# Loads and maxima of the expert weights on another timetable in the fill and the first iterations of attention

## The chip, the cores and the metric

One core of a Trainium2 chip runs the whole program. The metric is the device time of one execution in microseconds (us). TensorE is called PE, VectorE DVE, ScalarE ACT, GpSimd POOL and SyncE SP; SP does nothing but issue DMAs, and ACT and POOL issue some too. L12 is line 12 of the kernel.

## The reference

A block of attention and then a block of eight experts, each with a norm before and after and a residual. x has 16 sequences of 512 tokens and a width of 256, in fp32; attention has 16 heads of 16. In the experts each token goes to the two of highest probability.

```python
x = x + layernorm(attn(layernorm(x)))       # inside attn: LN, qkv, softmax(q k / 4) v, W_out, + residual
h = layernorm(x)
probs = softmax(h @ router)                 # [tokens, 8]
w, idx = top_k(probs, 2);  w = softmax(w)
y = sum over the two experts e: w_e * ((silu(h @ gate[e]) * (h @ up[e])) @ down[e])
x = x + layernorm(y)
```

The kernel scales the expert weights by a power of two before it splits them into two fp16 halves. For that it needs the largest magnitude of the gate weights of all experts, of the up weights and of the down weights. Each of the three tensors is 4 MB.

## The kernel before

The program has a preparation (weights turned, constants), attention, experts and a final norm. Only attention is touched.

Attention works on one sequence an iteration, pipelined over iterations: `iterations` (L403) calls every engine's `body(b)` for b = -2, -1, 0, ... to B + 2, with B = 16. Each body has 16 steps s, and a step has 4 turns r. Work of sequence d stands in the body of iteration b = d - lag, and what falls outside 0 to B - 1 is left out. So b = -2 and b = -1 are the fill: the first has only the norm of sequence 0 on DVE, POOL and ACT; the second projects it to q and k in steps 1 to 12. Steps are written as (b, s). Each engine takes its instructions in the order written, and semaphores tie them together; nothing in this order is planned by a program.

In a full step PE forms four blocks of scores in the form that is used for the maximum (`sm`, L723), and DVE takes the maximum of each (`a_mx`, L1055). There are two `sm` banks, so PE can be two blocks ahead of DVE. PE also forms the same scores turned (`stp`, L731), from which ACT makes the exponentials (`probs`, L834), and adds the products with v (L701). `sm` runs half an iteration ahead: steps 8 to 15 of iteration b work on heads of sequence b + 1.

The operands of the next sequence come along a chain that is part of the change's working:
- z (normed input) is turned by PE (`zt`); ACT copies the high part (`z_hi`, L752), DVE subtracts to get the low part (`z_lo`, L884). In the fill at steps 1 and 2.
- PE projects it in four groups `qk` 0 to 3 (L32 to L34), ACT takes `qk_hi` (L755) and DVE `qk_lo` (L891), at steps 3, 4, 11 and 12 of DVE and ACT.
- SP writes each group to DRAM with six DMAs (`write_qk`, L418 to L427), two groups to a pair. When the pair has landed, SP reads it back stacked, `q_st` and `k_st` (`stack`, L438). `sm` waits for that at steps 8 (first pair) and 0 (second pair).
- The row of score maxima goes to DRAM (`mt_d<-a_mt`, L444) and back (`q_st<-mt_d`, L447), one after the other on SP, behind the stack load. `stp` waits for it.

SP's order in one body is: row 1, stack 3, write 0, write 1, stack 0, row 2, stack 1, row 3, write 2, write 3, stack 2, row 0. Each of these waits in place, so whatever is late holds all behind it.

Beside this work the weights are read for their maxima, in 12 loads of 1 MB, each of two DMAs of 512 KB that ACT issues (`load_w`, L796 to L801), into two buffers (`w_raw`). Load n (n of 2 or more) waits on ACT until maximum n - 2 is done, since it takes over that buffer. DVE forms the twelve maxima (L1048, one instruction of 128x2048 each) and waits for the load in place. Both are put at the start of a step by the two tables of L399 to L401: `w_loads` maps a step to the loads that ACT issues ahead of that step's exponentials, and `w_reduces` maps a step to the maxima that DVE forms ahead of that step's score maxima. All twelve are joined at (2, 15) (`partial_max`).

Of the kernel before, what the change touches and what calls it, by code (L numbers as in the profile page):

```python
# [274 lines left out]
def attention(nc, W, R, x, y_d, x2_d, xn2_d, table_d, sum_d, qk_d, mt_d, wm_d, router, w_src, w_max, cleared):  # L275
# [6 lines left out]
    with ExitStack() as ctx:  # L282
# [102 lines left out]
        def before(b, kind, i):  # L385

            at = [(k, j) for _, k, j, _ in USES].index((kind, i))
            for back in range(1, 4 * len(USES)):
# [3 lines left out]
                if BANK[k, j] == BANK[kind, i] and there(it, lag):  # L392
# [3 lines left out]

        w_loads = {(-2, 0): (0, 1), (-1, 4): (2, 3), (0, 7): (4, 5), (0, 12): (6, 7), (1, 5): (8, 9), (1, 12): (10, 11)}  # L399
        w_reduces = {(-1, 2): (0,), (-1, 4): (1,), (-1, 8): (2, 3), (0, 9): (4,), (0, 10): (5,), (0, 14): (6,),  # L400
                     (0, 15): (7,), (1, 7): (8,), (1, 8): (9,), (1, 14): (10,), (1, 15): (11,)}  # L401

        def iterations(eng, body):  # L403

# [1078 lines left out]
def build(nc, x, gamma, beta, w_qkv, b_qkv, w_out, b_out, router, w_gate, w_up, w_down, out):  # L1483
# [15 lines left out]
    with ExitStack() as outer:  # L1499
        def sb(name, shape, dt=F32):  # L1500
            return outer.enter_context(nc.sbuf_tensor(name, shape, dt))
        ident, neg_half = sb("ident", [P, P]), sb("neg_half", [P, 4])
        w_max = sb("w_max", [P, 12])
        place = sb("place", [P, E])
        w_src = [[w[e].rearrange("(c p) f -> p c f", p=P) for e in range(E)] for w in (w_gate, w_up, w_down)]
        cleared = outer.enter_context(nc.semaphore("cleared"))
        R = {"ident": ident, "neg_half": neg_half, "place": place,
             "w_scale": sb("w_scale", [P, 3]), "g_scale": sb("g_scale", [P, 1]), "u_scale": sb("u_scale", [P, 1]),
             "y_scale": sb("y_scale", [P, 1]), "y_scale2": sb("y_scale2", [P, 1]),
             "tile_e": sb("tile_e", [P, tiles_of(T)], I32), "tile_off": sb("tile_off", [P, tiles_of(T)], I32)}  # L1510
        weights, over = ExitStack(), ExitStack()
        with ExitStack() as ctx:
            W = shared(nc, ctx)
            W["ident"], W["neg_half"], W["place"] = ident, neg_half, place
            W.update(until_last_product(nc, over))
            prepare_weights(nc, W, x, w_qkv, b_qkv, w_out, b_out, gamma, beta, xn2_d, table_d, sum_d, cleared)
            over.close()
            for part in ("hi", "lo"):
                R[part] = weights.enter_context(nc.sbuf_tensor(f"we_{part}", [P, E * WE], F16, side="right"))
            attention(nc, W, R, x, y_d, x2_d, xn2_d, table_d, sum_d, qk_d, mt_d, wm_d, router, w_src, w_max, (cleared, 16 * clears(T)))  # L1520
        with ExitStack() as ctx:
            def sc(name, shape, dt=F32):
                return ctx.enter_context(nc.sbuf_tensor(name, shape, dt))
            R.update({"x2_ahead": sc("x2_ahead", [P, ahead(T), 4, 256]), "x2_ahead_in": ctx.enter_context(nc.semaphore("x2_ahead_in"))})
            experts(nc, R, table_d, xn2_d, sum_d, x2_d, T)
            weights.close()
            finish(nc, R, sum_d, out, T)
# [25 lines left out]
```

## Time and profile before

| | us |
|---|---|
| median of three runs | 2105.02 |
| lowest, highest | 2102.78, 2124.1 |
| the profiled execution, its own time | 2108.31 |
| its span in the trace | 2106.8 |

All times in the rows count from the start of this span. The page's totals are PE 1724.3 us busy (82%), DVE 1347.4 (64%), ACT 1042.8 (49%), POOL 878.8 (42%). These are shares over all stages. The fill of attention lasts from about 30 to 100 us, the full iterations follow with 76 to 87 us each up to about 1340, then come the experts. To read the rows below: in a timeline a row is the start, the duration, engine, line, operation and tiles of one instruction or of several in a row (x2); in brackets the engine's idle time ahead of it and what ended it. Of a row that joins several, the duration runs from the first's start to the last's end.

### The profile page before, as it was taken

The numbers are of one execution on the slowest core, as the hardware profiler recorded it, in microseconds if no ns is written. First come the engines' busy times: TensorE is split into PE (matmuls) and PEld (weight loads), VectorE is DVE, ScalarE is ACT, GpSimd is POOL, SyncE is SP. The second block draws the span as 40 slices with busy tenths as digits, with TensorE's granted clock in tenths as the row PEclk, the third lists the DMA queues.
The fourth block names the chain that finished last, engine by engine and source line by source line (L and its number), as shares of the span: only waits on it lengthen the run. The fifth ranks groups of instructions, "written<-read, shape, count | busy, mean of one in ns | idle before, by whom it ended". The sixth has DMA issues, their size and how long they took to land. (4 is left out here: it accounts for less than half of the span.)

```text
span 2106.8 us, 40516 instructions
## 1 busy us (share of the span) xinstructions
PE 1724.3 (82%) x11404; PEld 1074.3 (51%) x11404; DVE 1347.4 (64%) x2818; ACT 1042.8 (49%) x1877; POOL 878.8 (42%) x1104
## 2 busy tenths in 40 slices
PE   2578888889999898989889889712999999999940
PEld 1234344344444444444444444412888888888830
DVE  5566978888787887888888878453333333333338
ACT  1145555566566566566556556532444444444425
POOL 3001111243233333333324314574666666666648
PEclk9578889998898999899998889755999999999975
DMA  4545644555545545446446445153698676666748
GB/s 159 134 117 158 188 140 113 130 148 129 138 117 134 133 117 143 124 117 161 107 122 155 107 108 153 60 172 81 102 164 165 121 106 101 99 104 102 99 88 271
DMA packets 247660, 273.13 MB, mean 130 GB/s; under 512 B 121904, under 2 KB 185392, under 8 KB 247408
## 3 DMA queue, kind: packets, MB, share of 16 engines
q1 hardware_dynamic: 177024, 154.81, 31.2%
q0 software_dynamic: 45040, 87.33, 20.3%
q10 hardware_dynamic: 25472, 29.36, 4.3%
q8 instruction: 75, 1.23, 0.3%
q14 instruction: 49, 0.40, 0.1%
HBM read 138.91 MB, written 113.87 MB: 120 GB/s over the span
## 5 line engine op out<-in xcount | busy, mean ns | idle before, releaser
L834 ACT ACTIVATE probs<-stp 128x512 f32<-128x512 f32 x1024 | 572.6, 598 | 527.6 <-PE stp L731 523.4
L1055 DVE TENSOR_REDUCE a_mx<-sm 128x1 f32<-128x512 f32 x1024 | 680.4, 682 | 226.4 <-PE sm L723 224.1
L723 PE MATMUL sm<-k_st,q_st 48*128 48x512 f32 x1024 | 475.0, 518 | 119.9 <-DVE a_mx L1055 79.4
L731 PE MATMUL stp<-q_st,k_st 50*128 50x512 f32 x1024 | 464.9, 519 | 30.0 <-DMA q_st<-mt_d 27.5
L723 PEld LDWEIGHTS sm<-k_st,q_st 48*128 48x128 f32 x1024 | 189.9, 205 | 490.7 <-DVE a_mx L1055 303.6
L701 PE MATMUL cacc<-probs,v_aug 128*32 128x512 f32 x2048 | 312.6, 686 | 1.3 <-ACT probs L834 1.2
L1351 DVE SCALAR_TENSOR_TENSOR e_h<-ps_u,u_scale,e_sg 128x512 f32<-128x512 f32 x142 | 106.6, 750 | 312.0 <-PE ps_u L1271 310.1
L1241 POOL DMA_INDIRECT sum_d<-e_yw,e_pair x142 | 226.4, 1595 | 171.9 <-ACT e_yw L1325 142.1
L731 PEld LDWEIGHTS stp<-q_st,k_st 50*128 50x128 f32 x1024 | 185.5, 204 | 47.9 <-DMA q_st<-mt_d 18.5
L1269 PE MATMUL ps_g<-e_x_t,we_hi 128*128 128x256 f16 x568 | 155.6, 274 | 49.7 <-DMA e_x_t<-e_xg 49.4
L1314 ACT ACTIVATE e_sg<-ps_g,g_scale 128x512 f32<-128x512 f32 x142 | 97.5, 687 | 189.9 <-PE ps_g L1271 184.1
L501 POOL TENSOR_SCALAR a_rs<-a_st 128x4 f32<-128x4 f32 x48 | 12.0, 250 | 419.7 <-DVE a_st L851 418.5
L1230 POOL DMA_INDIRECT e_xg<-xn_d,e_pair x142 | 142.4, 1003 | 53.3 <-issue 43.0
L1270 PE MATMUL ps_g<-e_x_t,we_hi 128*128 128x256 f16 x568 | 155.4, 274 | 0.0
L1270 PE MATMUL ps_u<-e_x_t,we_hi 128*128 128x256 f16 x568 | 155.4, 274 | 0.0
L1271 PE MATMUL ps_u<-e_x_t,we_lo 128*128 128x256 f16 x568 | 155.4, 274 | 0.0
L1269 PE MATMUL ps_u<-e_x_t,we_hi 128*128 128x256 f16 x568 | 155.4, 274 | 0.0
L1271 PE MATMUL ps_g<-e_x_t,we_lo 128*128 128x256 f16 x568 | 155.4, 274 | 0.0
L1282 PE MATMUL ps_y<-we_hi,e_h_t 128*128 x568 | 154.8, 273 | 0.7 <-DVE e_h_t L1356 0.7
L1283 PE MATMUL ps_y<-we_hi,e_h_t 128*128 x568 | 154.8, 273 | 0.0
L1284 PE MATMUL ps_y<-we_lo,e_h_t 128*128 x568 | 154.8, 273 | 0.0
L543 POOL DMA_INDIRECT table_d<-pay,a_row_i x128 | 131.2, 1025 | 47.8 <-issue 33.8
(199 smaller groups left out, 2990.5 us busy)
## 6 DMA issues: line engine op xcount, KB each, us to landing
qk_d<-qk_hi SPq DMA_DIRECT2D x256, 128.0 KB, 2.4
q_st<-qk_d SPq DMA_DIRECT2D x128, 192.0 KB, 3.4
k_st<-qk_d SPq DMA_DIRECT2D x128, 192.0 KB, 4.4
qk_d<-qk_lo SPq DMA_DIRECT2D x128, 128.0 KB, 3.8
y_d<-a_y POOLq DMA_DIRECT2D x16, 512.0 KB, 4.7
a_xp<-in_L_attn_hidden_states POOLq DMA_DIRECT2D x16, 512.0 KB, 8.1
a_yp<-y_d POOLq DMA_DIRECT2D x16, 512.0 KB, 9.1
sum_d<-zeros SPq DMA_DIRECT2D x16, 512.0 KB, 4.1
```

Of the source, the lines that this page charges most:

```text
L701: last = te.matmul(cacc[32 * h:32 * h + 32, :], v_aug[:, jq, HG * gq + h, :], probs[:, jq % 2, h, :], start=(jq == 0), stop=(jq == 3), ski ...
L723: te.matmul(sm[r % 2][:], q_st[at:at + KR, ga, slot, t * P:(t + 1) * P], k_st[at:at + KR, ga, slot, :], start=True, stop=True).then_inc(sm ...
L731: te.matmul(stp[r % 2][:], k_st[at:at + KM, g, r // 2, j * P:(j + 1) * P], q_st[at:at + KM, g, r // 2, :], start=True, stop=True).then_inc ...
L834: sc.activation(probs[:, j % 2, r, :], stp[r % 2][:], ACT.Exp, scale=HD ** -0.5).then_inc(exp_done, 1)
L1055: ve.reduce_max(mx[:, ga % 2, row:row + 1], sm[r % 2][:], AX_X).then_inc(max_done[r % 2], 1)
L1241: pool.indirect_dma_start(sum_d, bass.IndirectOffsetOnAxis(ap=pair[:, k, s, 2:3], axis=0), yw[:, k % 4, s, :], None, compute_op=ALU.add).t ...
L1269: te.matmul(out, weight("hi", e, at, P), x_hi, start=(c == 0), stop=False)
L1270: te.matmul(out, weight("hi", e, at, P), x_lo, start=False, stop=False)
L1271: last = te.matmul(out, weight("lo", e, at, P), x_hi, start=False, stop=(c == 1))
L1282: te.matmul(out, hh_, weight("hi", e, at, 256), start=(c == 0), stop=False)
L1283: te.matmul(out, hl_, weight("hi", e, at, 256), start=False, stop=False)
L1284: last = te.matmul(out, hh_, weight("lo", e, at, 256), start=False, stop=(c == 3))
```

## The change

Both tables get other entries; the code that uses them and all the work stay. Twelve loads and twelve maxima are there as before, in the same order on the same engines. The table shows where each stands.

| loads | step before | after | maxima | step before | after |
|---|---|---|---|---|---|
| 0, 1 | (-2, 0) | (-2, 0) | 0; 1 | (-1, 2); (-1, 4) | (-1, 6); (-1, 7) |
| 2, 3 | (-1, 4) | (-1, 14) | 2; 3 | (-1, 8) both | (0, 3); (0, 4) |
| 4, 5 | (0, 7) | (0, 7) | 4; 5 | (0, 9); (0, 10) | (0, 10); (0, 11) |
| 6, 7 | (0, 12) | (0, 14) | 6; 7 | (0, 14); (0, 15) | (1, 2); (1, 3) |
| 8, 9 | (1, 5) | (1, 6) | 8; 9 | (1, 7); (1, 8) | (1, 9); (1, 10) |
| 10, 11 | (1, 12) | (1, 13) | 10; 11 | (1, 14); (1, 15) | (2, 1); (2, 2) |

```diff
-        w_loads = {(-2, 0): (0, 1), (-1, 4): (2, 3), (0, 7): (4, 5), (0, 12): (6, 7), (1, 5): (8, 9), (1, 12): (10, 11)}
-        w_reduces = {(-1, 2): (0,), (-1, 4): (1,), (-1, 8): (2, 3), (0, 9): (4,), (0, 10): (5,), (0, 14): (6,),
-                     (0, 15): (7,), (1, 7): (8,), (1, 8): (9,), (1, 14): (10,), (1, 15): (11,)}
+        w_loads = {(-2, 0): (0, 1), (-1, 14): (2, 3), (0, 7): (4, 5), (0, 14): (6, 7), (1, 6): (8, 9), (1, 13): (10, 11)}
+        w_reduces = {(-1, 6): (0,), (-1, 7): (1,), (0, 3): (2,), (0, 4): (3,), (0, 10): (4,), (0, 11): (5,), (1, 2): (6,),
+                     (1, 3): (7,), (1, 9): (8,), (1, 10): (9,), (2, 1): (10,), (2, 2): (11,)}
```

## Rows read from the trace of the kernel before

**Rows 1.** Busy time by stage: stretch, length, busy us and instructions by engine, PEclk, DMA, GB/s.
```profile
101.00:187.00 86.00, 68.03 (x320) 29.50 (x320) 59.24 (x100) 42.33 (x79) 8.36 (x11) 0.77 0.53 148
187.00:269.00 82.00, 68.37 (x367) 31.91 (x367) 67.03 (x127) 43.68 (x82) 10.16 (x14) 0.88 0.53 160
269.00:347.00 78.00, 66.89 (x388) 31.14 (x387) 61.65 (x132) 46.06 (x86) 14.78 (x18) 0.91 0.50 130
```

**Rows 2.** Timeline of PE, 60 to 204: start, us, work, count, [idle before <-releaser].
```profile
66.25 0.79 PE L723 MATMUL sm<-k_st,q_st 48*128 48x512 f32 x2 [18.14 <-DMA k_st<-qk_d]
...
144.27 0.80 PE L731 MATMUL stp<-q_st,k_st 50*128 50x512 f32 x2 [6.20 <-DMA q_st<-mt_d]
...
186.35 0.49 PE L723 MATMUL sm<-k_st,q_st 48*128 48x512 f32 x1 [3.38 <-DMA k_st<-qk_d]
...
203.15 0.47 PE L32 MATMUL misc<-z_hi,wq_hi 128*128 128x512 f32 x1 [1.23 <-DVE z_lo L884]
```

**Rows 3.** Timeline of DVE in the fill, 36 to 60.
```profile
39.67 2.27 DVE L1048 TENSOR_REDUCE w_max<-a_w_raw 128x1 f32<-128x2048 f32 x1
41.87 0.68 DVE L884 TENSOR_TENSOR z_lo<-misc,z_hi 128x512 fp32r<-128x512 f32 x1
...
51.26 0.75 DVE L891 SCALAR_TENSOR_TENSOR qk_lo<-misc,b_col,qk_hi 128x512 fp32r<-128x512 f32 x1 [1.96 <-ACT qk_hi L755]
```

**Rows 4.** Timeline of ACT and its DMA issues in the fill, 36 to 52.
```profile
39.29 0.60 ACT L752 ACTIVATE z_hi<-misc 128x512 fp32r<-128x512 f32 x1 [0.26 <-PE misc L633]
...
45.64 4.85 ACTq L800 DMA_DIRECT2D a_w_raw<-_L_ffn_kernel_gating_EDF  x4
50.54 0.69 ACT L755 ACTIVATE qk_hi<-misc,b_col 128x512 fp32r<-128x512 f32 x1 [4.22 <-issue]
```

**Rows 5.** Timeline of PE, last product of qk 1 in the fill.
```profile
47.53 0.58 PE L34 MATMUL misc<-z_hi,wq_lo 128*128 128x512 f32 x1
```

**Rows 6.** Timeline of SP's DMA issues in the fill, 44 to 64.
```profile
47.19 2.56 SPq L427 DMA_DIRECT2D qk_d<-qk_hi  x4
49.80 1.36 SPq L427 DMA_DIRECT2D qk_d<-qk_lo  x2
52.10 1.09 SPq L427 DMA_DIRECT2D qk_d<-qk_hi  x2
...
54.73 1.25 SPq L427 DMA_DIRECT2D qk_d<-qk_hi  x2
60.07 0.82 SPq L438 DMA_DIRECT2D q_st<-qk_d  x2
```

**Rows 7.** DMA issues: line, engine, count, KB each, median us to landing.
```profile
qk_d<-qk_hi SPq DMA_DIRECT2D x256, 128.0 KB, 2.4
...
a_w_raw<-in_L_ffn_kernel_up_EDF ACTq DMA_DIRECT2D x8, 512.0 KB, 7.5
```

**Rows 8.** Waits of SP's queue at the fill's end, 92 to 101: total, times, longest us.
```profile
SPq L447 <- DMA mt_d<-a_mt: 4.2, 1, 4.2
SPq L41 <- DMA qk_d<-qk_hi: 3.9, 1, 3.9
```

**Rows 9.** Waits of SP's queue at the end of iteration 0, 162 to 188.
```profile
SPq L41 <- DMA qk_d<-qk_hi: 7.5, 1, 7.5
SPq L447 <- DMA mt_d<-a_mt: 5.5, 1, 5.5
```

**Rows 10.** Timeline of all engines at the two ends, 81 to 83 and 162 to 164.
```profile
81.02 2.38 SPq L427 DMA_DIRECT2D qk_d<-qk_hi  x4
...
82.45 0.69 ACT L755 ACTIVATE qk_hi<-misc,b_col 128x512 fp32r<-128x512 f32 x1 [3.35 <-PE misc L34]
...
162.40 0.38 ACTq L800 DMA_DIRECT2D a_w_raw<-in_L_ffn_kernel_up_EDF  x1
...
163.17 1.09 SPq L427 DMA_DIRECT2D qk_d<-qk_hi  x2
```

**Rows 11.** Timeline of DVE in the loop, 117 to 274, first maxima of a step.
```profile
117.95 1.29 DVE L1055 TENSOR_REDUCE a_mx<-sm 128x1 f32<-128x512 f32 x2 [1.62 <-PE sm L723]
...
121.95 1.29 DVE L1055 TENSOR_REDUCE a_mx<-sm 128x1 f32<-128x512 f32 x2 [0.26 <-PE sm L723]
...
160.47 1.29 DVE L1055 TENSOR_REDUCE a_mx<-sm 128x1 f32<-128x512 f32 x2 [0.79 <-PE sm L723]
...
205.25 1.29 DVE L1055 TENSOR_REDUCE a_mx<-sm 128x1 f32<-128x512 f32 x2 [1.65 <-PE sm L723]
...
273.54 1.29 DVE L1055 TENSOR_REDUCE a_mx<-sm 128x1 f32<-128x512 f32 x2 [0.86 <-PE sm L723]
```

**Rows 12.** Waits of PE for score maxima, 144 to 180.
```profile
PE sm L723 <- DVE a_mx L1055: 2.4, 2, 1.4
```

**Rows 13.** Wait of SP's queue beside loads 4 and 5, 131 to 140.
```profile
SPq L447 <- DMA mt_d<-a_mt: 5.3, 1, 5.3
```

## What I expect, worked out before the run

> **What bounds the kernel now.** I read three views. The table by stage comes first: the first two full iterations of attention last 86 and 82 us, the third 78, and in none of them is an engine full (PE 66.9 to 68.4 us busy, DVE 59 to 67) [rows 1]. The loop is a chain through all engines, so a microsecond counts only if it stands where the chain is waiting. The timelines of the fill come second: PE stands still for 18.14 us until stacked operands land (66.25) [rows 2], and what it waits for goes through DVE, ACT and SP. The gaps that DVE has in the first iterations come third; they say which step start can swallow a maximum of 2.27 us. The end of the kernel isn't touched, and nothing there depends on the loads but the twelve maxima being done by (2, 15). I count steps as (iteration, step): PE's first score products, at 66.25, open (-1, 8), and each step has four score maxima on DVE (L1055), which I counted to place the rows.
>
> **The fill: what is taken away.** Two weight maxima stand in the way. The one at (-1, 2) runs at 39.67 for 2.27 us, and z_lo starts only at 41.87, although ACT's z_hi ended at 39.9 [rows 3, 4]: z_lo moves to 40.0, 1.9 earlier, and with it the six products of qk 0 and the start of SP's writes, 47.19 to 45.3 [rows 6]. The one at (-1, 4) is worse, as load 3 waits for it on ACT: the four issues take from 45.64 to 50.49, and qk_hi of the second group starts at 50.54 although its matmuls ended at 48.11 [rows 4, 5]. Without it qk_hi starts at 46.2 and qk_lo ends at 47.7 in place of 52.0 [rows 3]. SP then never waits between the two halves: 12 writes take 4.0 + 3.9 us of issue (47.19 to 51.16 and 52.10 to 55.98), so they run from 45.3 to 53.2, and the last starts at 52.6. Now, beside 2 MB of weights, SP waits from 55.98 to 60.07 for the landing [rows 6]; a write's median to landing is 2.4 [rows 7], which gives 55.0 for the first stack load in place of 60.07. **Gain 5.1**; if the landing stays as slow as now, 2.9. Maxima 0 and 1 go to (-1, 6) and (-1, 7). There DVE has nothing else but one group of statistics until the first scores at 66.25 (new about 61): 4.5 us in a hole of over 10, so they cost nothing. If that hole were gone they would cost 4.5.
>
> **The fill: what is put in.** Loads 2 and 3 (four DMAs of 0.5 MB [rows 7], four issues on ACT) are issued at (-1, 14). ACT has nothing between qk_hi 3 and z there, so they go out right behind qk_hi 3 and cost ACT nothing, but they meet the writes of the second pair, the stack load behind them and the row of maxima. The trace has this meeting once with the load (at the end of iteration 0) and once without (here). Landing of the last write after its issue: 7.5 against 3.9 us; the row of maxima on its way to DRAM: 5.5 against 4.2 [rows 8, 9]. So at most 3.6 + 1.3 = 4.9, at least 0. I take **3.0**, above the middle, because PE here waits for these transfers with nothing else to do, and below the end, as the load starts about 2 us after the first write (issued behind qk_hi 3, at 83.1 against 81.02) and not 0.8 before it (162.40 against 163.17) [rows 10].
>
> **The maxima in the full loop.** Ten instead of eight now stand there, each 2.27 us. What one costs is 2.27 less DVE's gap at its new place, less what it costs now at its old one.
> - (0, 3) and (0, 4), new (maxima 2, 3): gaps 1.62 and 0.26 [rows 11]: 0.65 + 2.0 = **2.6**. They also hold up qk_lo, from which writes and stack follow, so nothing later takes this back. Bounds 0.7 (only one shows) to 4.5.
> - (0, 9), (0, 10) become (0, 10), (0, 11): the one at 11 finds a gap of 0.79 [rows 11]: **1.5**, since at 9 it cost nothing: from 144 to 180 PE waited only twice for score maxima, 2.4 us in all [rows 12], and by the count of maxima both at steps 12 and 13. Bounds 0 to 2.3.
> - (0, 14), (0, 15) become (1, 2), (1, 3). They are free now: behind them PE waits 3.38 us for k_st, a DMA [rows 2]. At (1, 2) DVE is without a gap up to z_lo, for which PE waits 1.23 us already [rows 2]: 2.2; (1, 3) has the qk gap, 1.65 [rows 11], so 0.6. **2.9**, bounds 1.0 to 4.5.
> - (1, 7), (1, 8) become (1, 9), (1, 10): **0**, bounds -2.0 to 1.0; 9 and 10 were harmless in iteration 0.
> - (1, 14), (1, 15) become (2, 1), (2, 2): gap 0.86 [rows 11] and none: 1.4 + 2.3 = **3.7**, less 0 for the old place, which again lies ahead of a wait for k_st. Bounds 1.5 to 4.5.
>
> Together 10.7.
>
> **The other loads.** None of them waits: the maxima that free its buffers come three steps or more ahead, as (0, 4) ahead of (0, 7), so ACT's exponentials, queued behind the issues, aren't held up. 4, 5 stay. 6, 7 go two steps on, out of the writes and onto stack load and maxima row: the 3.6 us on the writes go, but the load at (0, 7), which lies so already, made the row take 5.3 and PE wait 6.20 us for it [rows 2, 13]. 8 to 11 go one step on, towards the same place. I set this at **0**, with -3 to +4 as bounds (most of the write's 3.6 gained, or 1.3 on the row at three places).
>
> Sum: -5.1 + 3.0 + 10.7 + 0 = **+8.6** on the profiled run's 2108.3 us, 2116.9. That run is 3.3 above the median of the three, 2105.0, so I forecast 2113.6, written 2113.
>
> The Trainium skill (DMA: Bandwidth & Descriptors, Queues, rings and completion order) says that each DMA engine goes round between the queues that have work, packet by packet. That speaks against the move: a 16 KB row in SP's queue behind stack loads gives way to ACT's load at every turn. By this rule the 0 for the other loads would be a cost; the row's 5.3 and 5.5 us beside loads against 4.2 agree.
>
> **Rivals.**
> - A, the fill decides and the loop absorbs (0.20). DVE is busy only 62 to 67 of 78 to 82 us [rows 1], so late maxima may be caught up by later gaps, as those at (0, 9) to (0, 15) are. Then the loop costs next to nothing: -5.1 + 3.0 = -2.1, about 2103. Against it: each new place lies ahead of z_lo or qk_lo, where the chain starts. It decides if under 2.1 of the 10.7 us come.
> - B, the loads collide with stack and maxima row at their new places (0.15). As at (0, 7), PE waits about 5 us more at (0, 0), (1, 0) and (2, 0) each: 15 in place of my 3.0, +20.6, about 2126, less if the old contention goes. For it: 6.20 us [rows 2]. Against: the load at (0, 7) starts together with the row, here it has 2 to 5 us of lead.
> - C, faster by more (0.05): the collision costs nothing, and iteration 0 gets rid of its wait for k_st of 3.38 us [rows 2]: -5.1 - 3.4 + 1.5 = -7, about 2098.
> - D, nothing moves (0.05): the start of the first scores isn't what the loop waits for, and all cancels, 2105 within 1.
>
> My forecast has 0.55, with its own range 2107 to 2119. Cutting A at its lower side and B at its upper, the range is **2099 to 2123**. This measurement can tell about 1%, 21 us, from no change. Faster by over that: 0.02. Slower by over that, above 2126, is the upper part of B: 0.05. Within: 0.93.
>
> **What the new profile would show.** z_lo of the second half at 40, no pause of SP between its twelve writes, the first stack load at 55 and PE's first score at 61 instead of 66.25. Iteration 0 starts only about 2 us earlier than now, as SP waits longer for the writes before it. Iterations 0 and 1 longer by some 4 and 3 us, iteration 2 by 4, with DVE's gaps at (0, 3), (1, 3), (2, 1) gone and PE's wait for z_lo at (1, 2) and (2, 2) grown by 2 or more. Wrong in the first half if the stack load doesn't come near 55; in the second if iteration 2, which has no weight work now, isn't longer.

## The result, and the profile after

| | before | after |
|---|---|---|
| median of six runs each, us | 2113.66 | 2135.12 |
| lowest to highest | 2102.78 to 2124.1 | 2123.37 to 2141.88 |
| the profiled execution, its own time | 2108.31 | 2135.93 |

The ratio is 1.009, with an interval of 1.0054 to 1.0126: slower by 11 to 27 us, 19 at the middle. I had forecast 8.5 slower, in a range that ends at 2123 (18 above the 2105 of that time). Direction right, size and range wrong.

The change does in the fill what it was said to do. DVE and SP there, after (answers to [rows 3, 6]):

```profile
40.01 0.69 DVE L884 TENSOR_TENSOR z_lo<-misc,z_hi 128x512 fp32r<-128x512 f32 x1 [0.16 <-ACT z_hi L752]
...
46.53 0.75 DVE L891 SCALAR_TENSOR_TENSOR qk_lo<-misc,b_col,qk_hi 128x512 fp32r<-128x512 f32 x1 [1.27 <-ACT qk_hi L755]
47.19 4.47 DVE L1048 TENSOR_REDUCE w_max<-a_w_raw 128x1 f32<-128x2048 f32 x2
```
```profile
45.34 2.44 SPq L427 DMA_DIRECT2D qk_d<-qk_hi  x4
...
51.66 1.24 SPq L427 DMA_DIRECT2D qk_d<-qk_hi  x2
54.79 0.82 SPq L438 DMA_DIRECT2D q_st<-qk_d  x2
```

z_lo starts at 40.0, SP writes from 45.3 without a pause, and the first stack load is issued at 54.8, 5.3 us earlier. PE's timeline (answers to [rows 2], and the first scores of iterations 0, 1 and 2):

```profile
60.82 0.80 PE L723 MATMUL sm<-k_st,q_st 48*128 48x512 f32 x2 [15.05 <-DMA k_st<-qk_d]
...
97.83 0.79 PE L723 MATMUL sm<-k_st,q_st 48*128 48x512 f32 x1 [2.95 <-DMA k_st<-qk_d]
100.05 0.80 PE L731 MATMUL stp<-q_st,k_st 50*128 50x512 f32 x2 [1.43 <-DMA q_st<-mt_d]
...
139.85 0.79 PE L723 MATMUL sm<-k_st,q_st 48*128 48x512 f32 x1 [5.23 <-DMA k_st<-qk_d]
143.75 0.80 PE L731 MATMUL stp<-q_st,k_st 50*128 50x512 f32 x2 [3.12 <-DMA q_st<-mt_d]
...
189.75 0.79 PE L723 MATMUL sm<-k_st,q_st 48*128 48x512 f32 x1 [6.35 <-DMA k_st<-qk_d]
...
206.23 0.50 PE L723 MATMUL sm<-k_st,q_st 48*128 48x512 f32 x1 [1.29 <-DVE a_mx L1055]
...
208.73 0.66 PE L32 MATMUL misc<-z_hi,wq_hi 128*128 128x512 f32 x1 [1.41 <-DVE z_lo L884]
...
235.68 0.50 PE L723 MATMUL sm<-k_st,q_st 48*128 48x512 f32 x1 [2.62 <-DMA k_st<-qk_d]
...
283.40 0.50 PE L723 MATMUL sm<-k_st,q_st 48*128 48x512 f32 x1 [3.04 <-DMA k_st<-qk_d]
```

PE's first scores come at 60.8 and not at 66.2. By PE's first product for exponentials (stp) only 1.1 us of that are left (100.05; before 101.11). The wait of 3.38 us at 186.35 has become 6.35 at 189.75, and there are waits of 2.6 and 3.0 at 235.68 and 283.40. What stands behind them is seen on SP. It issues the row of maxima right behind the stack load (four DMAs, 0.75 MB in all), and the two land together: at (1, 0) after, the last `k_st` lands at 189.71 and the row at 189.90. So SP's wait for the row also tells how late the operands are that PE waits for. Rows of after for 131 to 141, 162 to 191, 226 to 237 and 276 to 285 (answers to [rows 9, 13]):

```profile
SPq L447 <- DMA mt_d<-a_mt: 7.5, 1, 7.5
```
```profile
SPq L447 <- DMA mt_d<-a_mt: 8.6, 1, 8.6
SPq L41 <- DMA qk_d<-qk_hi: 6.7, 1, 6.7
```
```profile
SPq L447 <- DMA mt_d<-a_mt: 8.6, 1, 8.6
```
```profile
SPq L447 <- DMA mt_d<-a_mt: 6.5, 1, 6.5
```

The same four rows of maxima took 5.3, 5.5, 2.8 and 5.7 us before. Beside the first three of after a weight load is still moving. Beside the fourth none is: loads 10 and 11 landed at 275.3, and the row was issued at 276.1. In the third place (loads 8, 9, one step later) a 16 KB row now waits 8.6 us for its way to DRAM where it waited 2.8:

```profile
SPq L447 <- DMA mt_d<-a_mt: 2.8, 1, 2.8
```

(that row is of the kernel before, 224 to 229). The other part is on DVE. Its timeline after, around (1, 2) and (1, 3):

```profile
202.71 0.67 DVE L1055 TENSOR_REDUCE a_mx<-sm 128x1 f32<-128x512 f32 x1
203.31 2.26 DVE L1048 TENSOR_REDUCE w_max<-a_w_raw 128x1 f32<-128x2048 f32 x1
205.50 1.27 DVE L1055 TENSOR_REDUCE a_mx<-sm 128x1 f32<-128x512 f32 x2
...
207.91 0.68 DVE L884 TENSOR_TENSOR z_lo<-misc,z_hi 128x512 fp32r<-128x512 f32 x1
208.50 0.68 DVE L1055 TENSOR_REDUCE a_mx<-sm 128x1 f32<-128x512 f32 x1
209.10 2.28 DVE L1048 TENSOR_REDUCE w_max<-a_w_raw 128x1 f32<-128x2048 f32 x1
212.29 1.29 DVE L1055 TENSOR_REDUCE a_mx<-sm 128x1 f32<-128x512 f32 x2 [0.91 <-PE sm L723]
```

DVE has no gap from 202 to 211.4. PE's qk products start 18.1 us after the iteration's first maximum (208.73, 190.65) where it was 16.2 (203.15, 186.95). Counting four score maxima a step gives the length of each stretch (us, one execution each; the last two are kernels of the next section). A weight maximum stands ahead of the score maxima of its step, so the one at (1, 9) falls into the stretch that ends at (1, 9):

| stretch | before | after | loads_back | all_small |
|---|---|---|---|---|
| (0, 1) to (0, 5) | 17.2 | 18.1 | 18.1 | 18.1 |
| (0, 5) to (0, 9) | 25.9 | 24.0 | 24.2 | 20.3 |
| (0, 9) to (0, 11) | 9.0 | 11.8 | 11.8 | 11.8 |
| (0, 15) to (1, 1) | 15.1 | 18.4 | 15.1 | 15.6 |
| (1, 1) to (1, 3) | 9.1 | 12.5 | 12.6 | 12.1 |
| (1, 7) to (1, 9) | 10.1 | 15.6 | 13.7 | 9.8 |
| (1, 9) to (1, 11) | 8.4 | 12.2 | 12.0 | 12.0 |
| (1, 11) to (1, 15) | 23.5 | 21.4 | 23.6 | 21.8 |
| (1, 15) to (2, 1) | 8.3 | 14.6 | 9.0 | 9.0 |
| (2, 1) to (2, 3) | 9.1 | 12.6 | 12.6 | 12.2 |

A mark for the whole is the joining of the twelve maxima at (2, 15). It stood at 342.4 and stands at 366.6, 24.2 later:

```profile
L1003 DVE TENSOR_REDUCE a_wm<-w_max x1: 153/153/153, 366.6 to 366.6; 128x3 f32<-128x12 f32 x1
```

From there to the end the two executions run alike (1764 us before and 1768 after), so the change is over at iteration 3. Over all kernels of this study this remainder, which no edit touches, goes from 1758 to 1776 us.

### The profile page after: what moved, and what is told of

Read it like the earlier page. It is cut to its first block and busy times, and to the rows that moved or that the text cites. A ratio compares the mean times of both kernels' runs of the same rounds, so it can differ in the third digit from the quotient of the medians.

```text
span 2134.4 us, 40516 instructions
## 1 busy us (share of the span) xinstructions
PE 1739.1 (81%) x11404; PEld 1079.6 (51%) x11404; DVE 1348.0 (63%) x2818; ACT 1043.2 (49%) x1877; POOL 878.2 (41%) x1104
## 3 DMA queue, kind: packets, MB, share of 16 engines
q8 instruction: 75, 1.23, 0.3%
## 5 line engine op out<-in xcount | busy, mean ns | idle before, releaser
L723 PE MATMUL sm<-k_st,q_st 48*128 48x512 f32 x1024 | 480.7, 524 | 131.1 <-DVE a_mx L1055 79.4
L1314 ACT ACTIVATE e_sg<-ps_g,g_scale 128x512 f32<-128x512 f32 x142 | 97.5, 687 | 190.1 <-PE ps_g L1271 184.3
```

Of the source, the lines that this page charges most:

```text
L723: te.matmul(sm[r % 2][:], q_st[at:at + KR, ga, slot, t * P:(t + 1) * P], k_st[at:at + KR, ga, slot, :], start=True, stop=True).then_inc(sm ...
```

## The experiments

Each was timed in five rounds against the kernel before (12 runs, both_small 7, to 17 to 35 of the kernel before). Executions of one kernel spread over 1%, so ratios decide; the mark and the stretches are of one execution and may be off by several us. The profiled execution of loads_back was the fastest of its 12, those of after_small, before_small and half_starts the slowest of theirs.

**fill_only.** From the kernel before, only the fill's part:

```diff
-  w_loads   (-1, 4): (2, 3);   w_reduces (-1, 2): (0,), (-1, 4): (1,), (-1, 8): (2, 3)
+  w_loads   (-1, 14): (2, 3);  w_reduces (-1, 6): (0,), (-1, 7): (1,), (0, 3): (2,), (0, 4): (3,)
```

> Only the fill's part of the change: loads 0 to 3 and maxima 0 to 3 as in the changed kernel, loads 4 to 11 and maxima 4 to 11 as before. Mark: the joining of the twelve maxima at (2, 15), L1003, at 342.4 us in the kernel before and about 24 us later in the changed one. Theory T (the loads that were moved onto the stack load and the row of maxima cost about half of the change, the maxima at the head of the chain the other half): -1 for the fill, +1 to +3 for maxima 2 and 3, so the mark at 341 to 346 and a ratio to before of 0.999 to 1.002. Rival F (the load that now meets the second pair of writes costs more than the fill gives back and shifts every later meeting): mark at 350 or later, ratio 1.004 or more.

Ratio 0.9997 (0.9972 to 1.0023), first stp product at 100.0. The mark stood at 349.5, over the 346 that was named; 5.8 of its 7 us arose at one place, (2, 0). SP waited 6.2 us for the row there (262 to 283), though loads 10 and 11 stand where they stood before and had landed 3.7 us before the row was issued; what moved beside it was 1.2 MB of POOL's queue.

```profile
SPq L446 <- DMA mt_d<-a_mt: 6.2, 1, 6.2
```

The ratio bears out T, the mark doesn't, and by the interval F is out: the fill's part is neutral. My terms for it summed to +0.5.

**loads_back.** From the kernel after, loads 6 to 11 at their old steps:

```diff
-  w_loads   (0, 14): (6, 7), (1, 6): (8, 9), (1, 13): (10, 11)
+  w_loads   (0, 12): (6, 7), (1, 5): (8, 9), (1, 12): (10, 11)
```

> The changed kernel with loads 6 to 11 put back to the steps they had before, (0, 12), (1, 5), (1, 12); all maxima as changed. Theory T: the lengthened wait for the row of maxima goes, SP waits for the row 3 to 6 us after those loads and not 8 to 9, mark L1003 10 to 13 us earlier than in the changed kernel, at 353 to 357, ratio to before 1.004 to 1.006. Rival M (the maxima at the head of the chain alone cost the time, the longer waits for the row only fill time that is lost anyway): mark within 3 us of the changed kernel, ratio 1.008 to 1.010.

Ratio 1.0061 (1.0038 to 1.0083), mark 353.5, 13 earlier than after. The waits for the row at the last two of the three places, 225 to 230 and 266 to 274:

```profile
SPq L446 <- DMA mt_d<-a_mt: 3.8, 1, 3.8
```
```profile
SPq L446 <- DMA mt_d<-a_mt: 3.9, 1, 3.9
```

8.6 and 6.5 us have become 3.8 and 3.9. At the first of these two places (the middle of iteration 1) a load moved beside the row after and moves beside it no more. At the second that isn't the cause, as the load had landed in both kernels; POOL moved 1.6 MB beside the row after and 0.6 here. At the end of iteration 0 the row waits 5.4 where after has 8.6. Between fill_only and this kernel lie only maxima 4 to 11: 0.64%, 13 us. Between this one and after lie only loads 6 to 11: 0.3%, 6 us, with an interval from -3 to 15. M's 1.008 lies at the edge of the interval here, so the next kernel has to decide. (In kernels with an edited table of two lines all later lines count one lower: L446 is L447.)

**after_small.** The kernel after, loads 6 to 11 with 64 KB a DMA:

```diff
-  act.dma_start(to, src)
+  act.dma_start(to[:, 0:1, 0:128], src[:, 0:1, 0:128])     # n >= 6
```

> The changed kernel, in which loads 6 to 11 keep their place, waits and count of DMAs but bring 64 KB each in place of 512 KB, so the maxima of up and down weights are taken over part of the weights and old content of the buffer. Theory T: what collides is bytes, so the row's wait falls to 3 to 5 us at the ends of iterations 0 and 1 and in the middle of 1, and the mark comes 12 to 18 us earlier than in the changed kernel, at 348 to 354, ratio 1.002 to 1.005. Rival M: mark within 3 us of the changed kernel, ratio 1.008 to 1.010. Should the issues on ACT and not the bytes cost the time, the mark doesn't move either, but the row's wait falls.

Ratio 1.0025 (0.9998 to 1.0052), mark 348.2. The issues on ACT and the waits are all there, only bytes are gone, and 0.65% of the 0.9% with them, so M falls. This is what the bytes cost at their new places, not what the shift added; before_small below has the old places. The rows waited 6.5, 4.9 and 3.6 us. The first is above the 5 that I named, with no large load beside it; in the other kernels without a load there it waited 3.6 to 5.8. What made the rest, no run tells.

**idle_slots.** An attempt to put both where there is room:

```diff
-  w_loads   (-1, 14): (2, 3), (0, 7): (4, 5), (0, 14): (6, 7), (1, 6): (8, 9), (1, 13): (10, 11)
+  w_loads   (-1, 8): (2, 3), (0, 2): (4, 5), (0, 10): (6, 7), (1, 2): (8, 9), (1, 10): (10, 11)
+  w_reduces 2 to 11 at (0, 0), (0, 1), (0, 8), (0, 9), (1, 0), (1, 1), (1, 8), (1, 9), (2, 0), (2, 1)
+  if n == 2: act.wait_ge(stack_in[1], STACK)
```

> Fill as changed for maxima 0 and 1; all loads put where the DMA engines are idle in the trace: 2, 3 behind the landing of the first stack loads in the fill (ACT waits for it at (-1, 8)), 4, 5 at (0, 2), 6, 7 at (0, 10), 8, 9 at (1, 2), 10, 11 at (1, 10); maxima at the first two steps of each half iteration, (0, 0), (0, 1), (0, 8), (0, 9) and so on, where DVE has gaps of 1 to 4 us. Theory T: no load meets a row of maxima, so the fill's 5 us are kept, the 6.20 us wait at (0, 8) falls to about 2, and the mark comes 8 to 14 us earlier than in the kernel before, at 328 to 334, ratio 0.993 to 0.997. Rival M: the ten maxima cost 1 to 2 us each here too, mark at 340 to 352, ratio 0.999 to 1.004.

Ratio 0.9972 (0.9946 to 0.9997), mark 339.5: faster, by less than T said. Up to (1, 0) it was 7 us ahead of the kernel before, then 4.4 were lost up to (2, 0), among them 1.6 at (1, 3), (1, 4), behind the load at (1, 2), and 1.9 at (1, 8), where a maximum stands in both kernels.

**maxima_small, all_small, both_small.** The kernel after with one cause cut, the other, and both:

```diff
-  ve.reduce_max(w_max[:, n:n + 1], w_raw[:, n % 2, :], ...)
+  ve.reduce_max(w_max[:, n:n + 1], w_raw[:, n % 2, 0:(2048 if n < 2 else 128)], ...)    # maxima_small, both_small
-  act.dma_start(to, src)
+  act.dma_start(to[:, 0:1, 0:128], src[:, 0:1, 0:128])                                  # n >= 2: all_small, both_small
```

> The changed kernel, in which maxima 2 to 11 stay at their steps with all their waits but read 128 in place of 2048 columns, so they are short and the scales come from part of the weights; all loads are whole. Theory T (half loads, half maxima; the loads' part has been measured at 0.3 to 0.6%): the maxima's part goes, mark L1003 at 352 to 357 in place of 366.6, ratio to before 1.002 to 1.005, while the waits for the row of maxima stay at 7 to 9 us. Rival L (only the loads cost; the maxima fill time that PE waits for the row anyway): mark at 363 or later, ratio 1.008 to 1.010.

> The changed kernel with loads 2 to 11 of 64 KB in place of 512 KB a DMA, so the maxima come from part of the weights and old content. It tells what the load at (-1, 14) costs at the end of the fill. Theory T1 (this load delays writes, stack and row, as predicted, by about 3 us): the first exponentials of iteration 0 start 2 to 4 us earlier than in the changed kernel, at 96 to 98 us and not at 100. Rival T2 (the load costs about 1 us; the rest is lost because PE projects qk 3 at the 1.2 GHz level, as the clock doesn't come back earlier though the work does): they start within 1 us of the changed kernel wherever qk 3 runs at the low level. Mark at 342 to 350, ratio 1.000 to 1.004, the wait at (0, 8) gone as well.

> The changed kernel with both cuts: loads 2 to 11 of 64 KB a DMA and maxima 2 to 11 over 128 columns, so the scales come from part of the weights. If the two causes together are the whole of the change, the kernel is faster than before by the fill's 5 us and by what the loads and maxima cost in the kernel before: mark at 322 to 332 and ratio 0.991 to 0.996. If something third costs (the issues on ACT, the waits), the mark stays above 338 and the ratio above 0.998.

| | maxima whole | maxima cut |
|---|---|---|
| loads whole | 1.0090 (1.0054 to 1.0126), mark 366.6 | 1.0040 (1.0017 to 1.0063), mark 345.9 |
| loads cut | 0.9986 (0.9961 to 1.0012), mark 341.3 | 0.9905 (0.9870 to 0.9940), mark 329.5 |

Cutting the maxima gives 0.5 to 0.8%, cutting the loads 1.0 to 1.35%, both 1.85%, 39 us. both_small came a little beyond the 0.991 that was named and all_small below its 1.000, so nothing third as large as these is left: without either cause the kernel is 20 us faster than the one before. (The kernel before was not run with both cuts, so a third cost of a few us isn't excluded.) In maxima_small the mark came earlier than I had named, and SP waited 9.2 and 8.8 us for the rows at the end of iteration 0 and the middle of 1 (173 to 184, 216 to 227). So short maxima don't shorten these waits; the loads make them:

```profile
SPq L447 <- DMA mt_d<-a_mt: 9.2, 1, 9.2
```
```profile
SPq L447 <- DMA mt_d<-a_mt: 8.8, 1, 8.8
```

all_small also tells what the load at (-1, 14) costs. The first stp product of iteration 0 in it:

```profile
96.74 0.80 PE L731 MATMUL stp<-q_st,k_st 50*128 50x512 f32 x2 [1.62 <-DMA q_st<-mt_d]
```

96.7 against 100.05, 3.3 us earlier, with qk 3 at the low clock in both. T1 is right, T2 falls. The two kernels with this load cut have this product at 96.7 and 97.5, the five with the load whole at (-1, 14) at 99.1 to 101.2.

**before_small.** The kernel before with loads 4 to 11 of 64 KB a DMA.

> The kernel before with loads 4 to 11 of 64 KB a DMA in place of 512 KB, so the maxima of up and down weights come from part of them and old content. It tells what these loads cost where they stood before. Theory T: the 6.20 us wait at (0, 8) falls to 1 to 3, the 3.38 at (1, 0) to under 1.5, mark L1003 at 333 to 337 in place of 342.4, ratio 0.995 to 0.998. If the loads were hidden before the change: mark at 341 to 343, ratio 0.999 to 1.001.

Ratio 0.9972 (0.9943 to 1.0002), mark 340.2. PE's wait at (0, 8) fell to 1.7 us (130 to 145), the stretch (0, 5) to (0, 9) from 25.9 to 21.0. PE's wait at (1, 0) fell from 3.38 to 2.1, not under the 1.5 that I named. So the loads were not hidden before either. They cost about 6 us by the ratio, whose interval just takes in no difference. The mark is later than the 333 to 337 that I named; 4 us of that arose from (1, 9) to (1, 11), at the low clock (last section).

```profile
PE stp L731 <- DMA q_st<-mt_d: 1.7, 1, 1.7
```

**half_starts.** Loads where DMA has just gone idle, maxima away from the head of the chain:

```diff
+  w_loads   = {(-2, 0): (0, 1), (-1, 8): (2, 3), (0, 9): (4, 5), (1, 0): (6, 7), (1, 9): (8, 9), (2, 0): (10, 11)}
+  w_reduces = {(-1, 6): (0,), (-1, 7): (1,), (0, 0): (2,), (0, 1): (3,), (0, 14): (4,), (0, 15): (5,), (1, 7): (6,),
+               (1, 8): (7,), (1, 14): (8,), (1, 15): (9,), (2, 7): (10,), (2, 8): (11,)}
+  if n == 2: act.wait_ge(stack_in[1], STACK)
```

> A schedule built from the causes found. Fill as in idle_slots (maxima 0, 1 at (-1, 6), (-1, 7), loads 2, 3 behind the landing of the first stack loads). Every later load goes where the DMA engines have just gone idle, behind a row of maxima that has landed: 4, 5 at (0, 9), 6, 7 at (1, 0), 8, 9 at (1, 9), 10, 11 at (2, 0). The maxima go where they cost little in the kernel before: 4, 5 at (0, 14), (0, 15), 6, 7 at (1, 7), (1, 8), 8, 9 at (1, 14), (1, 15), 10, 11 at (2, 7), (2, 8), and 2, 3 at (0, 0), (0, 1). Theory T (loads cost when they meet stack load and row, maxima cost when they stand ahead of z_lo or qk_lo): no wait for a row above 5 us, mark L1003 at 328 to 336, ratio to before 0.993 to 0.997. Rival M (each of the ten maxima costs 1 us or more wherever it stands in the loop): mark at 338 or later, ratio 0.998 or more.

Ratio 0.9951 (0.9920 to 0.9982), 10 us faster than the kernel before and 29 faster than the one after, the best of the kernels that do all the work. At (1, 0) it is 13 us ahead of the kernel before. Mark:

```profile
L1003 DVE TENSOR_REDUCE a_wm<-w_max x1: 156/156/156, 333.9 to 333.9; 128x3 f32<-128x12 f32 x1
```

Two rows of maxima still took over 5 us (up to 5.2 of wait at 130 to 150), but these belong to the second row of a half iteration, which PE needs later (they stand beside loads; last section). At (1, 0) the row took SP 4.2, but then it had to come back while loads 6 and 7 were moving, and PE waited 5.73 us for that:

```profile
179.15 0.80 PE L731 MATMUL stp<-q_st,k_st 50*128 50x512 f32 x2 [5.73 <-DMA q_st<-mt_d]
```

T's ratio and mark came, its "no wait above 5" did not. idle_slots and half_starts moved loads and maxima together, so they don't price either alone.

## Why the prediction was wrong

**The fill, what is taken away: right.** 5.1 forecast; the first scores come 5.4 earlier. Each stage landed within 0.4 us of its sum, and maxima 0 and 1 lie in DVE's hole at no cost.

**The fill, what is put in: right in size, half right in its parts, one loss missing.** 3.0 for the load at (-1, 14); all_small measures 3.3. I had spread it over the writes and the row of maxima. It came on the writes alone: their landing took 7.1 us after the last issue where it took 4.5, and the row waited 3.0 and not 4.2, since the load had landed (89.3) before the row was issued (94.6). Iteration 0 began 1.1 earlier and not 2.1. At (-1, 11) another 1.8 us went, through the clock (last section), but they don't simply add: after_small didn't lose them, its writes landed 10.3 us after their last issue, and its first stp product came at 101.2. So the size of this loss at iteration 0 stays open.

**Maxima: the mechanism right, the sizes in part.** Maxima 4 to 11 had 8.1 us in my sum (1.5 + 2.9 + 0 + 3.7); fill_only to loads_back, between which only they move, measures 13, with an interval of some 7 us to either side, which doesn't exclude the 8.1. Piece by piece, in one execution of each:
- Maxima 2 and 3: (0, 1) to (0, 5) grows by 0.9 from before to after, and shrinks by 1.3 when they are cut (maxima_small, 16.8). Forecast 2.6.
- Maxima 4 and 5: (0, 5) to (0, 11) takes 36.0 us in fill_only and in loads_back. Forecast 1.5, came 0.
- Maxima 6 and 7: (1, 1) to (1, 3) is 3.5 longer in loads_back than in fill_only, and (0, 11) to (1, 1), which they left, 1.7 shorter. Forecast 2.9.
- Maxima 10 and 11: (1, 15) to (2, 3) takes 21.5 in loads_back and 17.4 before, 4.1 more. Forecast 3.7.
- Maxima 8 and 9, put at 0, were the term that was clearly off: (1, 7) to (1, 11) takes 25.8 in loads_back and 21.5 in fill_only. I had taken the new steps as harmless because they were so in iteration 0 of the kernel before, where PE had just waited 6.20 us. How much of these 4.3 us is the maxima and how much the clock, no run separates. (1, 9) to (1, 11) takes 12.0 at a granted clock of 0.53 in loads_back, 9.4 at 0.84 in maxima_small with the maxima cut, but also 12.4 at 0.50 in before_small, where no maximum stands in it.

**The other loads: the step that failed.** I put the shift of loads 6 to 11 at 0: up to 3.6 us gained where they leave the writes, at most 1.3 lost on each of three rows. Both prices were read at the end of iteration 0 of the kernel before, and neither is the load's. The 1.3 is 5.5 less 4.2. But loads 6 and 7 landed at 173.8, and the row that took 5.5 was issued at 180.7. From 181 to 187 only POOL's queue (q0) and SP's (q1) move anything:

```profile
q1 hardware_dynamic: 264, 0.66, 45.7%
q0 software_dynamic: 27, 0.08, 6.7%
```

So this was a row without a load. The same row after, 181 to 190, has ACT's queue (q10) beside it, with nearly twice SP's bytes, and takes 8.6:

```profile
q10 hardware_dynamic: 780, 1.49, 58.3%
q1 hardware_dynamic: 304, 0.80, 39.7%
```

The 3.6 is 7.5 less 3.9, for the landing of the writes. But the 7.5 come without the load too, as POOL issues four DMAs of 512 KB there (169.45 to 171.78): SP still waits 6.7 after, where loads 6 and 7 start behind the last write, and 7.5 in half_starts, where they start at 169.5, behind this wait (162 to 175):

```profile
SPq L41 <- DMA qk_d<-qk_hi: 7.5, 1, 7.5
```

So of the gain of 3.6 only 0.8 came there. In the middle of iteration 1 a gain on the writes did come (5.2 to 1.8, before 216 to 222, after 223 to 225), but the row lost more (2.8 to 8.6), and the stack load ahead of it as much: a row that meets a load costs 3 to 6 us and not 1.3.

How much this adds up to is less sure than that it costs. By the ratios of loads_back and after the shift is worth 6 us (from -3 to 15, so they alone don't prove it). By after_small the bytes of loads 6 to 11 cost 14 us at the new places, and by before_small those of 4 to 11 about 6 at the old ones. In the table the stretches behind the three rows are longer after than in loads_back by 3.3, 1.9 and 5.6 us, at (1, 0), (1, 8) and (2, 0). The 5.6 can't be put down to the shift: fill_only has loads 10 and 11 at their old step and takes 14.2 us from (1, 15) to (2, 1), as after does with 14.6. There POOL's bytes stood beside the row; whether the shift brought them there, no run tells.

The mechanism stood in my text as rival B with a chance of 0.15, 15 us at (0, 0), (1, 0) and (2, 0). It came at (0, 0) and (1, 0) with 3.3 us each, and at (1, 8), which B hadn't named, with 1.9. The range was too short for the same reason: it let either B come or the maxima, but both point the same way. By the ratios they add 6 and 5 us to my 8.6, which lies above 2123.

**What spoke against the 0.** PE's wait of 6.20 us at (0, 8), the one place in the trace before where a load moves beside the row, was in my text and not in my sum. The rule of the Trainium skill that I had cited (DMA: Bandwidth & Descriptors, Queues, rings and completion order: the engines go round between the queues) agrees with the rows of after: in the row's 8.6 us at (1, 0) ACT's queue and SP's both move. Of the two rows that I gave for it, the 5.3 stood beside a load, the 5.5 did not.

**The rest.** "Gaps of DVE at (0, 3) and (2, 1) gone" came true; at (1, 3) 0.91 us of it was left. PE's wait for z_lo at (1, 2) did not grow by 2 but from 1.23 to 1.41: PE was held up before it already, at score products whose bank DVE hadn't read (1.29 at 206.23, after). The cost was there, in another row than I had named. At (2, 2) it was the same, 1.23 and 1.41, with 1.29 at 299.48 before it. "Iterations 0 and 1 longer by 4 and 3, 2 by 4" came as 4.9, 11.4 and 10.6.

## What to carry to other kernels

Before moving a background load, write down what moves on the DMA engines in each stretch, of every queue; a stretch where they idle is worth more than a step at which the issuing engine has time. A small transfer on which everything waits is hurt out of proportion by a large load beside it (1.1 us became 5.2, last section), and behind a larger one in its queue it comes when that one comes. When you read a price off the trace, check that the load was still moving then: look up when it landed, and whose bytes moved instead. Price a moved piece of work at the new place by the gap that exists there, and don't carry a "free" over from a place where another stall had made the room.

## What the runs showed of the hardware

**A 16 KB row beside 2 MB.** half_starts has the cleanest case: the second row of a half iteration, with nothing ahead of it in SP's queue. SP waits 1.1 us for it where no load moves (103 to 106) and 5.2 where loads 4 and 5 do (139 to 146); it landed at 145.2, the last of these loads at 145.0:

```profile
SPq L447 <- DMA mt_d<-a_mt: 1.1, 1, 1.1
```
```profile
SPq L447 <- DMA mt_d<-a_mt: 5.2, 1, 5.2
```

The first row of a half iteration has the stack load ahead of it. With 1.3 to 1.9 MB of ACT's load moving beside it, it takes SP 7.0 to 9.2 us (nine times in five kernels); with 0.9 MB, at (0, 8) before, 5.3; with 0.5 MB at most 2.8 to 5.8 (once 6.5), but 5.7 to 7.3 at (2, 0) where POOL's queue moves 1.1 to 1.6 MB.

**The way back.** These are two DMAs of 8 KB. At (1, 0) before, PE's first product with them starts 1.9 us after the row has landed (188.4, 186.5), at (0, 8), with loads 4 and 5 moving, 6.1 (144.27, 138.1), and at (1, 0) in half_starts, with loads 6 and 7, 6.4 (179.15, 172.8).

**The clock doesn't follow the work.** In the fill of the kernel before, qk 3 ran from 80.75 on at the 2.4 GHz level, which had come back at about 79. After the change the same products start at 75.8, still at 1.2 GHz (granted clock 0.50 from 70 to 78), as their durations of 0.63 us against 0.39 show, and step (-1, 11) took 5.7 us instead of 3.9. In after_small the level came back at about 74 and the step took 3.9. In (1, 9) to (1, 11) the granted clock was 1.00 before and 0.52 after. What that alone is worth is seen in before_small, where no maximum stands in this stretch and the loads are small. The stretch table, before_small and then the kernel before:

```profile
227.00:239.40 12.40, 12.40 (x46) 5.11 (x44) 7.78 (x20) 4.39 (x8) 1.27 (x2) 0.50 0.01 3
```
```profile
233.30:241.70 8.40, 7.60 (x44) 3.38 (x44) 7.57 (x21) 4.71 (x9) 1.26 (x2) 1.00 0.03 7
```

The same two steps take 12.4 us at 0.50, PE busy throughout, and 8.4 at 1.00: 4 us. Where the level falls differs between executions, and that is a reason not to read a cause from one mark.
